# A split reduction for the last block of pair sums, and another order of the last layers on TensorE

**Trace summary.** One profiled execution on the slowest core, in us unless ns is written; L12 is line 12 of the kernel. 1 busy time (PEld: TensorE's weight loads), 2 busy tenths in 40 slices (PEclk: granted clock), 3 DMA queues, 4 the chain that ended last, 5 costly groups with the idle time before them and its releaser, 6 DMA issues.

```text
span 63.7 us, 876 instructions; the slowest of 8 cores (59.1 to 63.7 us)
## 1 busy us (share of the span) xinstructions
PE 50.0 (78%) x315; PEld 41.9 (66%) x315; DVE 35.1 (55%) x75; ACT 17.7 (28%) x45; POOL 42.5 (67%) x57
## 2 busy tenths in 40 slices
PE   5967999999999900099999999999739501999970
PEld 1233769977789300099999999999639402959930
DVE  1086800675999159463999994761790497004020
ACT  5305938059695000030101011011611300112230
POOL 2068888888889999999988888888988400000000
PEclk9999999999999999555589999999999995555899
DMA  0659999994000000000000000000000000000000
GB/s 0 80 58 261 299 269 312 295 331 71 5 5 10 0 5 5 5 5 5 10 5 5 5 4 5 5 14 5 4 5 5 5 0 5 0 0 0 0 0 0
DMA packets 2956, 3.35 MB, mean 53 GB/s; under 512 B 707, under 2 KB 2056, under 8 KB 2952
## 3 DMA queue, kind: packets, MB, share of 16 engines
q1 hardware_dynamic: 2120, 3.09, 17.7%
q0 software_dynamic: 832, 0.21, 3.4%
HBM read 3.30 MB, written 0.00 MB: 52 GB/s over the span
## 4 chain that ended last, share of the span: by engine, by line
POOL 62%; PE 12%; DMA 7%; issue 7%; DVE 4%; POOLq 2%; ACT 1%; SPq 1%
POOL emb L255 43%; POOL spacer L260 19%; PE wide L442 6%; DMA cols_i<-in_ids_cols 4%; DMA emb<-in_tbl,cols_i 4%; PE wide L448 3%; DVE summed L318 3%; POOLq L107 2%; PE wide L455 1%; DVE prod L311 1%; PE turned L433 1%; PE turned L455 1%; ACT h L589 1%; SPq L232 1%; ACT y L592 0%
## 5 line engine op out<-in xcount | busy, mean ns | idle before, releaser
L255 POOL DMA_INDIRECT emb<-in_tbl,cols_i x26 | 29.5, 1134 | 6.9 <-issue 4.1
L311 DVE TENSOR_TENSOR prod<-emb 128x320 f32<-128x320 f32 (+24 forms) x43 | 21.0, 537 | 10.7 <-DMA emb<-in_tbl,cols_i 10.7
L433 PE MATMUL turned<-consts_sb,prod 128*128 128x128 f32 (+1 forms) x104 | 14.8, 308 | 6.4 <-DVE prod L311 5.0
L433 PEld LDWEIGHTS turned<-consts_sb,prod 128*128 128x128 f32 (+1 forms) x104 | 14.3, 198 | 7.1 <-DVE prod L311 5.5
L394 PE MATMUL wide<-tbl_sb,onehot 128*128 128x128 f32 (+1 forms) x76 | 12.9, 329 | 0.0
L260 POOL MEMSET spacer<- 128x448 f32 x26 | 12.7, 488 | 0.0
L394 PEld LDWEIGHTS wide<-tbl_sb,onehot 128*128 128x128 f32 x76 | 11.5, 224 | 1.6 <-issue 1.5
L302 DVE COPY_PREDICATED wide<-bits,wide 128x128 f32<-128x128 int32 (+7 forms) x17 | 7.1, 449 | 5.0 <-PE wide L394 5.0
L442 PE MATMUL wide<-feat,w_sb 128*128 128x128 f32 x64 | 9.8, 314 | 0.0
L442 PEld LDWEIGHTS wide<-feat,w_sb 128*128 128x128 f32 x64 | 9.2, 227 | 0.4 <-issue 0.4
L547 ACT COPY feat<-turned 128x128 f32<-128x128 f32 (+1 forms) x8 | 2.1, 267 | 19.7 <-PE turned L433 19.7
(11 more groups left out here) (32 smaller groups left out, 20.1 us busy)
## 6 DMA issues: line engine op xcount, KB each, us to landing
w_sb<-in_w SPq DMA_DIRECT2D x1, 1024.0 KB, 10.1
tbl_sb<-in_small_tbl SPq DMA_DIRECT2D x2, 256.0 KB, 5.0
w_sb<-in_w SPq DMA_DIRECT2D x1, 512.0 KB
tbl_sb<-in_small_tbl SPq DMA_DIRECT2D x1, 480.0 KB, 6.4
emb<-in_tbl,cols_i POOLq DMA_INDIRECT x26, 2.5
tbl_sb<-in_small_tbl SPq DMA_DIRECT2D x1, 192.0 KB, 5.6
tbl_sb<-in_small_tbl SPq DMA_DIRECT2D x1, 160.0 KB, 6.4
consts_sb<-in_consts SPq DMA_DIRECT2D x1, 69.5 KB, 4.0
```

Of the source, the lines that this page charges most:

```text
L255: nc.gpsimd.indirect_dma_start(out=emb[:, t, LARGE_PLACE[f] * D:(LARGE_PLACE[f] + 1) * D], out_offset=None, in_=tables[f], in_offset=bass. ...
L311: return nc.vector.tensor_tensor(prod[:, t0:t1, r:r + m, :], a, b, ALU.mult)
L433: last = nc.tensor.matmul(into[0:rows, 0:P], src[:, d, :] if terms > 1 else summed[:, :], ident, is_transpose=True, start=(d == 0), stop=( ...
```

**Old kernel.**

- median of 3 runs (lowest to highest): 65.95 us (65.62 to 66.19)
- profiled execution, its time: 65.58 us
- its span, slowest core (core 5); other cores: 63.7 us; 59.1 to 62.5 us
- busy share of PE, DVE, ACT, POOL: 78%, 55%, 28%, 67%
- mean granted TensorE clock, core 5; core 2; core 0: 0.893; 0.918; 0.944
- chain that ended last: POOL, PE, DMA, DVE: 62%, 12%, 7%, 4%

**Task.**

```python
e = jnp.stack([tbl_f[ids[:, f]] for f in range(32)], axis=1)   # 2048 x 32 x 16, fp32
z = jnp.sum(e[:, row, :] * e[:, col, :], axis=2)               # all 496 pairs of fields
h = jnp.concatenate([z, dense_ctx], axis=1)                    # 496 + 16 = 512
h = jnp.maximum(h @ W_top1 + b_top1, 0.0)                      # 512 -> 512
h = jnp.maximum(h @ W_top2 + b_top2, 0.0)                      # 512 -> 256
y = h @ W_top3                                                 # 256 -> 1
```

**Modification.** The full reduction of block 3 of tile 1 is made in two instructions: the 81 pairs without field 31 ahead of the wait for field 31's gather, the 31 pairs with it after their products. TensorE turns block 3 only after layer 1 of block 2 and layer 3 of tile 0, and waits for both parts; ScalarE copies block 3's features after tile 0's `y`.

```diff
@@ -72,6 +72,7 @@
     LAST_PAIRS = NPAIR - LAST * P
+    EARLIER_PAIRS = LAST_PAIRS - (F - 1)
@@ -163,7 +164,7 @@
         halved = [sem(f"halved{r}") for r in range(len(rounds))]
         emb_ready = sem("emb_ready")
         paired = sem("paired")
-        summed_first = sem("summed_first")
+        summed_first, summed_earlier = sem("summed_first"), sem("summed_earlier")
         turned_ready, feat_ready = sem("turned_ready"), sem("feat_ready")
         sums1 = [sem(f"sums1_{t}") for t in range(T)]
         sums2 = [sem(f"sums2_{t}") for t in range(T)]
@@ -315,13 +316,23 @@
                 dve.wait_ge(paired, pairs_done(t, last_field(k)))
                 x = products(t, k)
                 if VECTOR_SUMS[t, k] == D:
-                    nc.vector.tensor_reduce(summed[:, :], x, AX.X, ALU.add).then_inc(summed_first, 1)
+                    a = EARLIER_PAIRS
+                    nc.vector.tensor_reduce(summed[:, a:], x[:, a:, :], AX.X, ALU.add).then_inc(summed_first, 1)
                 else:
                     nc.vector.tensor_tensor(x[:, :, 0:D // 2], x[:, :, 0:D // 2], x[:, :, D // 2:D], ALU.add
                                             ).then_inc(summed_first, 1)
 
+            def add_earlier_terms(t):
+
+
+                dve.wait_ge(paired, pairs_done(t, F - 2))
+                a = EARLIER_PAIRS
+                nc.vector.tensor_reduce(summed[:, 0:a], products(t, LAST)[:, 0:a, :], AX.X, ALU.add).then_inc(summed_earlier, 1)
+
             def multiply(m, t0, t1):
 
+                if m == F - 1 and (t0, LAST) in SUMS:
+                    add_earlier_terms(t0)
                 if m in LARGE_PLACE:
                     for t in range(t0, t1):
                         dve.wait_ge(gathered[t][LARGE_PLACE.index(m)], 16)
@@ -425,6 +436,8 @@
                 into = turned[i % 2]
                 if (t, k) in SUMS:
                     pe.wait_ge(summed_first, SUMS.index((t, k)) + 1)
+                    if k == LAST:
+                        pe.wait_ge(summed_earlier, 1)
                 else:
                     pe.wait_ge(paired, pairs_done(t, m))
                 rows, terms = LAST_PAIRS if k == LAST else P, terms_left(t, k)
@@ -488,10 +501,12 @@
                     last = layer_2(0, m, n, bank(4)[:, m * P:(m + 1) * P])
             last.then_inc(sums2[0], 1)
             for i, k in enumerate(REST[:-1]):
-                turn(done + i + 1)
+                if i + 1 < len(REST) - 1:
+                    turn(done + i + 1)
                 pe.wait_ge(feat_ready, done + i + 1)
                 layer_1(1, k)
             layer_3(0, bank(4)[0:1, 2 * P:3 * P], *[(h2_by["scalar"], N2)] * N2)
+            turn(done + len(REST) - 1)
             pe.wait_ge(feat_ready, done + len(REST))
             layer_1(1, LAST)
 
@@ -576,10 +591,11 @@
             layer_1_out()
             keep_feat(done)
             layer_2_out()
-            for i in range(done + 1, len(TURNS)):
+            for i in range(done + 1, len(TURNS) - 1):
                 keep_feat(i)
             act.wait_ge(sums3, 1)
             nc.scalar.copy(y[:, 0:P], bank(4)[0:1, 2 * P:3 * P]).then_inc(y_ready, 1)
+            keep_feat(len(TURNS) - 1)
 
             for n in range(1, N1, 2):
                 act.wait_ge(sums1[1], n + 1)
```

**After the run.** The kernel now needs 6.3% less time.

The changed kernel takes 61.86 us (median of 4 runs, 61.28 to 63.18) beside 65.84 us (median of 4, 65.62 to 66.19), so it is 4.0 us or 6% faster. The ratio is 0.9372, 95% interval 0.9242 to 0.9501. The forecast was 63.5 with a range of 62.6 to 64.7: the direction holds, the size does not.

What follows compares the result with a forecast made beforehand. It took the slowest core's tail to count: last product, block 3's reduction and transpose in line, then TensorE's layers, partly at half clock. Sum: 65.95 less 1 to 3.5, likeliest 2.4, so 63.5 us, range 62.6 to 64.7.

Steps and rivals of the forecast that it cites:

- the sum in two parts is complete 0.85 us earlier: VectorE's reduction of block 3 on core 5: early part 1.46 us, rest 0.56, complete near 52.85 instead of 53.70.
- block 3's layer 1 starts 3.0 us earlier on a core like core 5: TensorE on core 5: transpose starts near 53.0, block 3's layer 1 near 53.85 instead of 56.86.
- may only come later: TensorE's clock: if kept, block 3's layer 1 (2.08 us) shrinks by up to 1 us; half clock may instead come under layer 2.
- a core with a slow layer 2 of tile 0 gains only 1 us and sets the time: Core 2: moved layers at half clock last until 54.4, the transpose waits, block 3's layer 1 starts near 55; cuts the gain.
- the forecast's example: Core 2 before the change, where layer 2 took 3.20 us and ended at 51.75.

**Why the prediction was wrong.**

**The main cause, by measurement.** The change brings 4.0 us (65.84 to 61.86), because TensorE does two layers in the time in which it stood idle in front of block 3's transpose. These layers leave the end of the chain, and on seven of eight cores its clock no longer falls to half before its last layers. A tail shows this, measured on one core from the start of field 30's product to the last copy of `y`, in one profiled execution of each kernel. On core 5, whose clock had fallen, it was 12.79 us before; after the change it is 8.41 on an ordinary core, 4.4 us less. Block 3's layer 1 starts 3.2 us earlier, and from that start to the end it is 1.1 us less, for these layers now run at 2.4 GHz (granted clock 1.00) and not in part at 1.2 GHz (0.50).

How much the clock does by itself was measured by filling the idle stretch of the old kernel with ten dummy matmuls, with nothing moved. The time went from 65.85 to 63.15 us and the tail from 12.79 to 10.30 (10.27 on the one core of the old kernel that had full clock behind its transpose anyway), so 2.5 us. With the two layers moved and the sum in one part the tail was 9.30 on the four cores that had full clock from the transpose on, 1.0 less; with the whole change it is 8.41, 0.9 less. Counted in this order more than half of the 4.4 us is clock. Counted the other way, the earlier start first, it is 3.2 and 1.1: 1.4 us are saved by the clock or by the move, whichever comes first, since the two layers that stood between transpose and block 3's layer 1 made that distance 3.02 us at half clock and 1.64 at full.

The moved layers do what the dummies did: they fill 1.7 us of the idle stretch. The 4.4 us of the tail and the 4.0 of the time need not agree: the time also holds when the gathers of the slowest core end, and in the profiled execution one core still met a half clock. How much each makes is not shown.

Step by step:

- **The forecast said that the sum in two parts is complete 0.85 us earlier: right.** On core 5 the sum was complete 4.31 us after field 30's product started, and on core 7 after the change at 3.48: 0.83 us. The two reductions took 1.50 and 0.67 us (forecast 1.46 and 0.56), and field 31's product was delayed by about 0.5 us (forecast 0.55).
- **It said that block 3's layer 1 starts 3.0 us earlier on a core like core 5: right.** It started 7.47 us into the tail, and starts at 4.23: 3.2 us. The forecast did not see that 1.4 us of it could also be had without any move, by the clock, as the dummies showed.
- **It said that the low clock "may only come later", and left out the up to 1 us that a kept clock would bring: this step failed.** In the profiled execution after, the low clock came later on one core of eight. On the other seven block 3's layer 1 took 1.16 us instead of 2.08, and layer 2 of tile 1 2.02 instead of 2.32; from the start of block 3's layer 1 to the end these are 4.18 us (53.83 to 58.01 on core 1) against 5.32 (56.86 to 62.18 on core 5 before). These 1.1 us are missing in the forecast gain of 2.4. With them the forecast would have been 62.4, still above the measured 61.86.
- **It said that a core with a slow layer 2 of tile 0 gains only 1 us and sets the time: this failed too.** It let the moved layers run at half clock there, 2.7 us, with the transpose behind them. After the change core 3 was such a core (layer 2 took 2.83 us). Its moved layers ran in 1.06 and 0.60 us, for the clock was back by then, the transpose waited 0.3 us, and its tail was 8.71 us, where core 2 before, the forecast's example, had 11.77: 3.1 us less, not 1. With the two layers moved and the sum in one part two cores had a layer 2 of 3.49 and 3.18 us and tails of 9.30 and 9.29, like the 9.21 and 9.31 of the other two at full clock. This term had cut the forecast gain from 3.0 to 2.4. With both steps set right the sum is 65.95 less 3.0 and 1.1, 61.85 us; that it meets 61.86 so closely is luck, as it leaves out the late half clock and the gathers. The trace of the kernel before could have told: on core 2 layer 2 of tile 0 ended at 51.75 us, the granted clock is 0.50 up to 50.25 us, 0.74 in the mean up to 52.00 and 1.00 from there (the number behind POOL's busy time), so the moved layers would have begun at full clock.

```profile
48.00:50.25 2.25, 2.25 (x12) 2.25 (x11) 0.66 (x1) 0.27 (x1) 1.80 (x3) 0.50 0.04 5
50.25:52.00 1.75, 1.50 (x9) 1.30 (x8) 1.14 (x2) 0.21 (x1) 0.00 (x0) 0.74 0.02 3
52.00:53.84 1.84, 0.14 (x2) 0.17 (x3) 1.56 (x1) 0.41 (x2) 0.00 (x0) 1.00 0.01 4
```

- **The low clock that comes later is real, but on few cores.** Where it came after the change, layer 2 of tile 1 took 3.51 us and the tail 9.97, 1.5 us more than the others'. In single profiled executions it came on 4 of the 6 cores that idled 2.1 to 2.3 us before the transpose, with the layers moved and the sum in one part; on 1 of the 7 that idled about 1.3 us, with the whole change; and on none when five dummy matmuls filled that rest. These counts suggest, and do not show, that the split does a second thing beside its 0.9 us: it shortens the idle stretch that the moved layers leave. With these dummies the kernel took 61.92 us, no better than 61.86: on the two cores whose layer 2 of tile 0 was slow they held up the transpose by 1.0 us (4.86 us into the tail instead of 3.85).

The Trainium skill, "TensorE: Matmul & The Clock Gate", section "Part 1: The HAM clock gate", says that the throttled state is the default and that activity releases it. The runs agree: with the idle stretch filled by useless matmuls the granted clock stayed at 1.00 on core 5, and 1.92 us of layer 1 became 1.06.

Not settled: on which core and at what moment the clock falls differs between executions of one kernel, and no run here tells what decides it. That the remaining idle stretch of 1.3 us costs nothing on six cores and 1.5 us on a seventh was seen in one execution only.

**What to carry to other kernels.**

Where TensorE waits for a late input, look at the granted clock behind the wait before pricing an order of work: work moved into the wait can be worth its own time and also the difference between half and full clock for what follows. Price both, by rows at either clock (here 1.92 and 1.06 us of the same eight matmuls), and look at every core before, as one of them may already show the other clock (here a tail of 10.27 us beside 12.79). A few dummy matmuls in the gap measure the clock's part by itself. They are a remedy only where no core reaches that point late.

**What the runs showed of the hardware.**

- A half clock can arrive after the idle stretch, under dense work. With the two layers moved and the sum in one part core 7 idled 2.26 us, then ran block 3's layer 1 in 1.16 us, and only under the next layer was the clock 0.50 (window 56 to 58 us), with TensorE busy throughout that window:

```profile
54.00:56.00 2.00, 1.64 (x11) 1.43 (x12) 0.70 (x2) 0.81 (x3) 0.00 (x0) 0.96 0.00 0
56.00:58.00 2.00, 2.00 (x12) 2.00 (x11) 0.00 (x0) 0.19 (x1) 0.00 (x0) 0.50 0.00 0
```

- A transpose that starts 0.9 us sooner can be worth more than that: the kernel with the split sum in the old order took 64.29 us, 1.6 less than 65.85. There the clock was back for block 3's layer 1, on core 4 within the window of 56 to 58 us (0.98):

```profile
54.00:56.00 2.00, 2.00 (x10) 1.28 (x9) 0.00 (x0) 0.00 (x0) 0.00 (x0) 0.50 0.00 0
56.00:58.00 2.00, 2.00 (x17) 1.87 (x17) 0.70 (x2) 0.99 (x3) 0.00 (x0) 0.98 0.00 0
```

- Splitting a reduction costs little: 1792 elements per partition took 2.02 us in one instruction, 1296 and 496 took 1.50 and 0.67, 0.15 us more.
